# Attention and quantised feed-forward with LoRA: shared SBUF places for raw and low halves, pairs of integer weight blocks, LoRA splits on VectorE

## The chip, the cores and the metric

The kernel runs on all 8 cores of one Trainium2 chip. Each core takes two of the 16 batches; the cores share nothing. The metric is the device time in microseconds of the slowest core, median over executions.

## The reference

Each batch has 112 rows of 512. A cross-attention whose last 112 of 375 keys and values are made from the normalised rows themselves is followed by a 4-bit feed-forward net with LoRA branches:

```python
def dequant4bit(q, scale):
    return (q.astype(jnp.float32) - 7.5) * jnp.repeat(scale, BLOCK, axis=1)
...
x = x + attention(layernorm(x), mask, ctx, ctx, Wq, bq, Wk, bk, Wv, bv)
z = layernorm(x)
y1 = z @ w_up + b_up + z @ w_up_lora_a @ w_up_lora_b        # 512 -> 2048, rank 16
x2 = jax.nn.relu(y1)
y2 = x2 @ w_down + b_down + x2 @ w_down_lora_a @ w_down_lora_b
x = x + y2
```

All is float32. 112 of the 375 keys are new ones; the other 263 come from the context.

## The kernel before

Five programs are written out by hand, one for each engine, and meet through semaphores; each engine takes its rows strictly in the order written. SyncE issues every load on one queue.

To multiply float32 values, TensorE takes each operand as two halves, a rounded high part and the remainder. ScalarE makes the high half (a copy that rounds), VectorE or GpSimd the low half (raw less high), and TensorE adds three products of halves (`PASSES`). So almost every tile passes ScalarE and then VectorE or GpSimd before TensorE can take it.

The stages are: layer norm of x (statistics on VectorE, the root on GpSimd in `inv_root`), transposes, K, Q and V projections, scores, softmax, attention times values (`attend(b)`), the second layer norm (`attended`, `attended_stats`, `inv_root`, `y_apply`, which writes `x_norm`), transposes into `zT`, the product with the first LoRA matrix (`LORA_U`, stacked by `stack_low` into `u_stack`), and the feed-forward loop over 16 blocks of 128 hidden rows. In the loop, for block n:

- SyncE: `load_q(n)`, 512 KB of integer weights, up and down of one block, into one of three raw places (`q_raw`), once both of an older block are dequantised.
- VectorE: `dequantise_up(n+2)` (L589), `hid_low(n)` (L609), `dequantise_down(n+2)` (L597), `up_low(n+2)` (L602). The two dequantisations write `w_real`.
- ScalarE: `hidden(n)` (L424 and L425: bias and relu, raw and rounded), `up_high(n+2)` (L406), `down_high(n+2)` (L415).
- GpSimd: `down_low(n)` (L284) and, at fixed blocks, the low halves of the LoRA matrices (`a_low`, `b_low`) and the output bias (L324). Ahead of the loop, its first two LoRA pieces stand before the roots of the second layer norm.
- TensorE: `up(n)` (L803, 12 matmuls of 224 columns; L814, the LoRA part), then `lora_down_a(n-1)` (L822) and `down(n-1)` (L830, 6 matmuls of 512 columns). `up` waits for `up_lo`, `lora_down_a` for `hid_lo`, `down` for `down_lo`.

`keep_clock` puts matmuls of zeros into idle time; their numbers stand in `WARM`. The LoRA load is issued after the scales of the up weights and the first integer block, and SyncE waits for the low halves of the context keys before it issues the scales.

## Time and profile before

| | |
|---|---|
| median of 3 executions | 120.25 us (119.64 to 120.47) |
| span of the profiled execution, slowest core | 117.9 us |
| TensorE busy | 97.1 us, 82% |
| VectorE busy | 86.0 us, 73% |
| ScalarE busy | 54.6 us, 46% |
| GpSimd busy | 51.0 us, 43% |
| moved by DMA | 18.40 MB |

The profile page and the answers of the trace come from one execution, on its slowest core. Times are us from the start of the span. PE is TensorE, PEld its weight loads, DVE VectorE, ACT ScalarE, POOL GpSimd, SP SyncE. A row of a timeline gives start and length of an operation, its line, what it writes and reads, and in brackets how long the engine had idled and what ended that. Operations of one engine overlap a little: the next starts some 0.1 us before the one ahead of it is recorded as ended. The granted clock is that of TensorE, 1.00 being 2.4 GHz.

### The profile page before, as it was taken

How to read it: one execution, taken by the hardware profiler on the slowest of the kernel's cores; microseconds unless marked ns; L12 is line 12 of the kernel's file. 1: busy time of each engine (PE TensorE's matmuls, PEld its weight loads, DVE VectorE, ACT ScalarE, POOL GpSimd, SP SyncE). 2: the span in 40 equal slices, each digit the busy share in tenths (PEclk: the TensorE clock that was granted, in tenths of full speed). 3: DMA queues.
4: the chain of work that ended last, by engine and by line, in shares of the span. 5: the costliest groups of instructions: out<-in, count | busy, mean ns of one | idle time of the engine just before them, and what ended most of it. 6: DMA issues, size and time to landing. Idle time of an engine off the chain costs nothing.

```text
span 117.9 us, 1570 instructions; the slowest of 8 cores (114.1 to 117.9 us)
## 1 busy us (share of the span) xinstructions
PE 97.1 (82%) x556; PEld 77.8 (66%) x556; DVE 86.0 (73%) x123; ACT 54.6 (46%) x104; POOL 51.0 (43%) x42
## 2 busy tenths in 40 slices
...
GB/s 83 248 183 158 331 375 280 189 159 315 314 347 330 257 256 106 0 6 0 95 235 26 79 146 131 178 183 31 147 178 178 178 146 167 49 0 0 3 0 156
DMA packets 5991, 18.40 MB, mean 156 GB/s; under 512 B 800, under 2 KB 1024, under 8 KB 5728
## 3 DMA queue, kind: packets, MB, share of 16 engines
...
q8 instruction: 4, 0.07, 0.2%
q14 instruction: 3, 0.02, 0.1%
...
## 4 chain that ended last, share of the span: by engine, by line
PE 28%; DMA 24%; DVE 19%; POOL 7%; issue 7%; ACT 6%; SPq 5%; DVEq 1%; POOLq 0%; ACTq 0%
DMA lora_raw<-in_lora 14%; PE ps L830 11%; PE ps L803 10%; DMA kctx_raw<-in_ctx_k 10%; DVE w_real L597 5%; DVE w_real L589 4%; POOL kT L274 4%; DVE hidT L609 4%; DVE x_norm L495 3%; DVE up_w L602 3%; PE ps L822 3%; POOL lora_b_up L291 2%; ACT hid_raw L424 2%; PE ps L793 2%; ACT hidT L425 1%
## 5 line engine op out<-in xcount | busy, mean ns | idle before, releaser
L284 POOL TENSOR_TENSOR down_w<-w_real,down_w 128x512 fp32r<-128x512 f32 x16 | 24.6, 1536 | 27.1 <-ACT down_w L415 26.9
L803 PEld LDWEIGHTS ps<-xT,up_w 128*128 128x128 f32 x192 | 24.9, 202 | 4.3 <-DVE up_w L602 3.2
L803 PE MATMUL ps<-xT,up_w 128*128 128x224 f32 x192 | 25.6, 285 | 1.4 <-DVE up_w L602 1.2
L830 PE MATMUL ps<-down_w,hidT 128*112 128x512 f32 x96 | 26.1, 409 | 0.0
L609 DVE TENSOR_TENSOR hidT<-hid_raw,hidT 128x224 fp32r<-128x224 f32 x16 | 15.7, 979 | 5.3 <-ACT hidT L425 5.3
L830 PEld LDWEIGHTS ps<-down_w,hidT 128*112 128x112 f32 x96 | 16.4, 183 | 3.9
L415 ACT ACTIVATE down_w<-w_real 128x512 fp32r<-128x512 f32 x16 | 10.1, 631 | 17.8 <-DVE w_real L597 17.8
L589 DVE SCALAR_TENSOR_TENSOR w_real<-q_raw,scale_up_sb 128x512 f32<-128x512 int32 x16 | 14.2, 885 | 0.6 <-DMA q_raw<-in_q_up_down 0.6
L602 DVE TENSOR_TENSOR up_w<-w_real,up_w 128x512 fp32r<-128x512 f32 x16 | 14.0, 879 | 0.0
L597 DVE SCALAR_TENSOR_TENSOR w_real<-q_raw,scale_down_sb 128x512 f32<-128x512 int32 x16 | 13.1, 816 | 0.0
L406 ACT ACTIVATE up_w<-w_real 128x512 fp32r<-128x512 f32 x16 | 10.1, 629 | 6.3 <-DVE w_real L589 6.3
L726 PE MATMUL ps<-zeros 128*128 128x512 bf16 x26 | 9.4, 511 | 1.1 <-POOL zeros L259 1.1
L693 PE MATMUL ps<-xT,wq_split 128*128 128x224 f32 x48 | 7.2, 323 | 3.2 <-DVE wq_split L512 3.2
L274 POOL TENSOR_TENSOR kT<-kctx_raw,kT 128x1056 fp32r<-128x1056 f32 x2 | 4.9, 2454 | 10.9 <-ACT kT L361 10.9
L822 PE MATMUL ps<-hidT,lora_a_down 128*128 128x224 f32 x32 | 7.7, 323 | 2.2 <-DVE hidT L609 2.2
L693 PEld LDWEIGHTS ps<-xT,wq_split 128*128 128x128 f32 x48 | 7.1, 239 | 3.4 <-DVE wq_split L512 3.4
L424 ACT ACTIVATE hid_raw<-ps,cols_sb 128x224 f32<-128x224 f32 x16 | 6.9, 432 | 3.7 <-PE ps L814 3.7
L279 POOL TENSOR_TENSOR v_split<-v_raw,v_split 128x1024 fp32r<-128x1024 f32 x2 | 4.7, 2380 | 8.7 <-ACT v_split L370 8.7
L699 PE MATMUL ps<-ident,x_norm 112*128 112x112 f32 x16 | 3.1, 336 | 6.3 <-DVE x_norm L495 6.3
L699 PEld LDWEIGHTS ps<-ident,x_norm 112*128 112x128 f32 x16 | 2.1, 174 | 8.2 <-DVE x_norm L495 6.7
L822 PEld LDWEIGHTS ps<-hidT,lora_a_down 128*128 128x128 f32 x32 | 5.0, 196 | 3.7 <-DVE hidT L609 2.9
L425 ACT ACTIVATE hidT<-ps,cols_sb 128x224 fp32r<-128x224 f32 x16 | 7.0, 439 | 0.0
...
## 6 DMA issues: line engine op xcount, KB each, us to landing
...
```

Source lines behind the costliest of these rows:

```text
L274: pool.tensor_tensor(kT[1][:, b, :, S:KPAD], kctx_raw[:, b, :, :], raw(kT[0][:, b, :, S:KPAD]), ALU.subtract).then_inc(kctx_lo, 1)
L284: pool.tensor_tensor(down_w[n % SPLIT_SLOTS][1][:], w_real[:, n % REAL_SLOTS, 1, :], raw(down_w[n % SPLIT_SLOTS][0][:]), ALU.subtract).the ...
L406: act.activation(up_w[n % SPLIT_SLOTS][0][:].rearrange("p k h -> p (k h)"), w_real[:, n % REAL_SLOTS, 0, :], ACT.Copy).then_inc(up_hi, 1)
L415: act.activation(down_w[n % SPLIT_SLOTS][0][:], w_real[:, n % REAL_SLOTS, 1, :], ACT.Copy).then_inc(down_hi, 1)
L589: dve.scalar_tensor_tensor(w_real[:, n % REAL_SLOTS, 0, :].rearrange("p (k h) -> p k h", k=KT), q_raw[:, n % RAW_SLOTS, 0, :].rearrange("p ...
L597: dve.scalar_tensor_tensor(w_real[:, n % REAL_SLOTS, 1, :], q_raw[:, n % RAW_SLOTS, 1, :], -ZERO_POINT, scale_down_sb[:], ALU.add, ALU.mul ...
L602: dve.tensor_tensor(up_w[n % SPLIT_SLOTS][1][:].rearrange("p k h -> p (k h)"), w_real[:, n % REAL_SLOTS, 0, :], raw(up_w[n % SPLIT_SLOTS][ ...
L609: dve.tensor_tensor(hidT[1][:, n % 2, :], hid_raw[:, n % 2, :], raw(hidT[0][:, n % 2, :]), ALU.subtract).then_inc(hid_lo, 1)
L693: last = pe.matmul(dst, lhs(a, s), rhs(b, s), start=(s == 0 and (a, b) == PASSES[0]), stop=(s == steps - 1 and (a, b) == PASSES[-1]))
L803: pe.matmul(ps[:, HID[n % 2], 0:T], up_w[n % SPLIT_SLOTS][a][:, k, :], zT[b][:, k, :], start=(k == 0 and (a, b) == PASSES[0]), stop=False)
L822: mm = pe.matmul(ps[:, LORA_V, 0:T], lora_a_down[:, n, :, :, :].rearrange("p q j r -> p (q j r)"), hidT[b][:, n % 2, :], start=(n == 0 and ...
L830: mm = pe.matmul(ps[0:S, ACC[b], :], hidT[a][:, n % 2, rows_of(b)], down_w[n % SPLIT_SLOTS][c][:], start=(n == 0 and (a, c) == PASSES[0]), ...
```

## The change

- Raw, dequantised and low half of a weight share one place in SBUF: the low half is written over the raw one. The room goes to seven places for pairs of integer blocks (`pairs`, 1 MB loads, `load_q(i)` for i from 0 to 7) and eight for high halves (`highs`). Most loads no longer wait for the loop.
- Look-ahead `AHEAD` is 3 instead of 2. ScalarE's two roundings of a block become one of 1024 columns, `weights_high`. `dequantise_down(i)` does a pair. VectorE keeps the low half of the up weights (`weights_low`), GpSimd that of the down weights.
- The LoRA matrices' low halves (`a_low`, `b_low`) and the output bias (`add_bias`) move from GpSimd to VectorE. The A matrices are kept once instead of four times; `stack_high` copies the product to a second group of partitions.
- The LoRA load is issued once the K projection is done, behind the scales and the first pair. The scales of the up weights wait for nothing. Context values are loaded large parts first.
- Q has four PSUM banks, so its matmuls no longer wait for `q_low`. The exponentials stand ahead of the rounding of the context values, and both probability transposes ahead of the second V product. `up(1)` stands before `lora_up(0)`. `WARM[3]` is 8 instead of 7.

The core of the diff:

```diff
-WARM = (12, 0, 4, 7, 1, 2)
-RAW_SLOTS, REAL_SLOTS, SPLIT_SLOTS, AHEAD = 3, 2, 4, 2
+WARM = (12, 0, 4, 8, 1, 2)
+PAIR_SLOTS, HIGH_SLOTS, AHEAD = 7, 8, 3
...
+            def load_q(i):
+                if i in (2, 3):
+                    sp.wait_ge(qproj, KT)
...
+                elif i >= PAIR_SLOTS:
+                    sp.wait_ge(down_done, 2 * (i - PAIR_SLOTS) + 2)
+                slot = i % PAIR_SLOTS
+                sp.dma_start(pairs[slot][0][:].rearrange("p n w e -> p n (w e)"),
+                             q_up_down[2 * i:2 * i + 2].rearrange("n p w e -> p n (w e)")).then_inc(s_q[slot], 16)
 
             load_q(0)
-            sp.wait_ge(wk_lo, KT)
-            sp.wait_ge(wq_lo, 2)
+            sp.wait_ge(kproj, KT)
             sp.dma_start(lora_raw[:], lora).then_inc(s_lora, 16)
             load_q(1)
...
+            for b in range(NB):
+                inv_root(NB + b)
             for n in range(HT):
...
+                pool.wait_ge(w_hi, n + 1)
+                pool.tensor_tensor(w_low(n)[:, 1, :], w_real(n)[:, 1, :], raw(w_high(n)[:, 1, :]),
+                                   ALU.subtract).then_inc(down_lo, 1)
...
+            def weights_high(n):
...
                 act.wait_ge(up_real, n + 1)
...
+                act.wait_ge(down_real, n // 2 + 1)
+                act.activation(flat(w_high(n)[:]), flat(w_real(n)), ACT.Copy).then_inc(w_hi, 1)
...
             for n in range(HT):
                 hidden(n)
-                if n == 0:
-                    down_high(1)
                 if n + AHEAD < HT:
-                    up_high(n + AHEAD)
-                    down_high(n + AHEAD)
+                    weights_high(n + AHEAD)
...
+            def dequantise_down(i):
+
+                raw_tile, real, _ = pairs[i % PAIR_SLOTS]
+                dve.wait_ge(s_q[i % PAIR_SLOTS], 16 * (i // PAIR_SLOTS) + 16)
+                dve.scalar_tensor_tensor(real[:, :, 1, :], raw_tile[:, :, 1, :], -ZERO_POINT,
+                                         scale_down_sb[:].unsqueeze(1).broadcast_to([P, 2, E]),
+                                         ALU.add, ALU.mult).then_inc(down_real, 1)
...
             for n in range(HT):
-                if n + AHEAD < HT:
-                    dequantise_up(n + AHEAD)
+                ahead = n + AHEAD
                 hid_low(n)
-                if n + AHEAD < HT:
-                    dequantise_down(n + AHEAD)
-                    up_low(n + AHEAD)
+                if ahead - 1 < HT and n > 0:
+                    weights_low(ahead - 1)
+                if ahead < HT:
+                    dequantise_up(ahead)
+                    if ahead % 2 == 0:
+                        dequantise_down(ahead // 2)
+                if n == 0:
+                    weights_low(2)
+                elif n in (1, 4, 6):
+                    b_low(lora_b_up, LORA_B_UP, {1: 1, 4: 2, 6: 3}[n], H // 4, b_up_hi, 1 + (n > 1), b_up_lo)
+                elif n in (8, 9):
+                    add_bias(n - 8)
+                elif n == 10:
+                    b_low(lora_b_down, LORA_B_DOWN, 0, E, b_down_hi, 1, b_down_lo)
```

How the rows of VectorE stand in the loop. Before, from `hid_low(1)` on; `w_real` from `scale_up_sb` is `dequantise_up`, from `scale_down_sb` `dequantise_down`, `up_w` is `up_low`, `hidT1` is `hid_low`:

```order
L609 TENSOR_TENSOR hidT1_85<-hid_raw_83,hidT0_84 128x224
L597 SCALAR_TENSOR_TENSOR w_real_90<-q_raw_86,scale_down_sb_87 128x512
L602 TENSOR_TENSOR up_w3_1_102<-w_real_90,up_w3_0_101 128x512
L589 SCALAR_TENSOR_TENSOR w_real_90<-q_raw_86,scale_up_sb_112 128x512
L609 TENSOR_TENSOR hidT1_85<-hid_raw_83,hidT0_84 128x224
L597 SCALAR_TENSOR_TENSOR w_real_90<-q_raw_86,scale_down_sb_87 128x512
L602 TENSOR_TENSOR up_w0_1_96<-w_real_90,up_w0_0_95 128x512
L589 SCALAR_TENSOR_TENSOR w_real_90<-q_raw_86,scale_up_sb_112 128x512
```

Now, from `hid_low(1)` on; `w_lo` is `weights_low`, `lora_b_up` is `b_low`:

```order
L591 TENSOR_TENSOR hidT1_85<-hid_raw_83,hidT0_84 128x224
L586 TENSOR_TENSOR w_lo1_106<-w_real1_105,w_hi3_125 128x512
L572 SCALAR_TENSOR_TENSOR w_real2_108<-q_raw2_107,scale_up_sb_87 128x512
L580 SCALAR_TENSOR_TENSOR w_real2_108<-q_raw2_107,scale_down_sb_86 128x2x512
L598 TENSOR_TENSOR lora_b_up_82<-lora_raw_91,lora_b_up_82 64x512
L591 TENSOR_TENSOR hidT1_85<-hid_raw_83,hidT0_84 128x224
L586 TENSOR_TENSOR w_lo2_109<-w_real2_108,w_hi4_126 128x512
L572 SCALAR_TENSOR_TENSOR w_real2_108<-q_raw2_107,scale_up_sb_87 128x512
L591 TENSOR_TENSOR hidT1_85<-hid_raw_83,hidT0_84 128x224
```

Before, `up_low` and `dequantise_up` of the next block stood between `dequantise_down` and the next `hidT1`; now `hidT1` comes right behind the last dequantisation of an iteration, or behind `b_low`.

ScalarE in the loop, before, from `hidden(2)` on; `up_w` and `down_w` are the two roundings:

```order
L424 ACTIVATE hid_raw_83<-ps,cols_sb_50 128x224
L425 ACTIVATE hidT0_84<-ps,cols_sb_50 128x224
L406 ACTIVATE up_w0_0_95<-w_real_90 128x512
L415 ACTIVATE down_w0_0_103<-w_real_90 128x512
L424 ACTIVATE hid_raw_83<-ps,cols_sb_50 128x224
L425 ACTIVATE hidT0_84<-ps,cols_sb_50 128x224
L406 ACTIVATE up_w1_0_97<-w_real_90 128x512
```

Now, from `weights_high(5)` on, which stands behind `hidden(2)`; `w_hi` is `weights_high`, two blocks further ahead than the `hidden` behind it:

```order
L393 ACTIVATE w_hi5_127<-w_real2_108 128x1024
L401 ACTIVATE hid_raw_83<-ps,cols_sb_51 128x224
L402 ACTIVATE hidT0_84<-ps,cols_sb_51 128x224
L393 ACTIVATE w_hi6_128<-w_real3_111 128x1024
L401 ACTIVATE hid_raw_83<-ps,cols_sb_51 128x224
L402 ACTIVATE hidT0_84<-ps,cols_sb_51 128x224
L393 ACTIVATE w_hi7_129<-w_real3_111 128x1024
```

The two roundings became one, of up and down weights together, and stand one block further ahead.

VectorE around the attention before, from the evacuation of the new values of batch 0 (`v_raw`) on; `pT1` is the low half of the probabilities, `v_split1` that of the values:

```order
L539 TENSOR_TENSOR v_raw_69<-ps,rows_sb_51 112x512
L549 TENSOR_TENSOR pT1_75<-ps,pT0_74 128x336
L544 TENSOR_TENSOR v_split1_71<-v_raw_69,v_split0_70 128x512
L589 SCALAR_TENSOR_TENSOR w_real_90<-q_raw_86,scale_up_sb_112 128x512
L539 TENSOR_TENSOR v_raw_69<-ps,rows_sb_51 112x512
L549 TENSOR_TENSOR pT1_75<-ps,pT0_74 128x336
L544 TENSOR_TENSOR v_split1_71<-v_raw_69,v_split0_70 128x512
L597 SCALAR_TENSOR_TENSOR w_real_90<-q_raw_86,scale_down_sb_87 128x512
```

Now, where `v_lo` is that low half:

```order
L529 TENSOR_TENSOR pT1_76<-ps,pT0_75 128x336
L519 TENSOR_TENSOR v_raw_70<-ps,rows_sb_52 112x512
L529 TENSOR_TENSOR pT1_76<-ps,pT0_75 128x336
L572 SCALAR_TENSOR_TENSOR w_real0_102<-q_raw0_101,scale_up_sb_87 128x512
L524 TENSOR_TENSOR v_lo_71<-v_raw_70,v_hi_72 128x512
L580 SCALAR_TENSOR_TENSOR w_real0_102<-q_raw0_101,scale_down_sb_86 128x2x512
L519 TENSOR_TENSOR v_raw_70<-ps,rows_sb_52 112x512
L586 TENSOR_TENSOR w_lo0_103<-w_real0_102,w_hi0_122 128x512
L524 TENSOR_TENSOR v_lo_71<-v_raw_70,v_hi_72 128x512
```

The first dequantisation stood behind the low half of batch 0 and now stands ahead of it; the down weights of the first pair and `weights_low(0)` stand ahead of that of batch 1.

## Rows read from the trace of the kernel before

**Rows 1.** Spans of the cores: the slowest one, and the granted clock.
```profile
core 3: 117.9 us, clock 0.928
```
**Rows 2.** The chain of waits, late steps and end: start us, us, what.
```profile
24.91 16.52 DMA lora_raw<-in_lora
...
100.71 1.39 PE ps L830 x6
102.10 1.33 PE ps L803 x12
...
103.54 0.38 PE ps L822 x2
...
113.18 0.47 PE ps L845
```
**Rows 3.** Stretches: length, then busy us of PE, PEld, DVE, ACT, POOL, clock, DMA.
```profile
60.40:64.30 3.90, 2.19 (x15) 2.01 (x16) 3.90 (x4) 0.63 (x1) 3.90 (x3) 0.92 0.33 119
64.30:67.80 3.50, 3.50 (x15) 2.79 (x15) 3.33 (x4) 1.90 (x4) 2.21 (x2) 0.60 0.32 69
75.40:79.20 3.80, 3.36 (x22) 2.62 (x22) 3.80 (x4) 1.30 (x3) 3.40 (x2) 1.00 0.69 222
79.20:82.90 3.70, 3.41 (x24) 2.91 (x24) 3.47 (x6) 2.47 (x5) 1.57 (x2) 1.00 0.28 71
97.00:100.20 3.20, 3.20 (x23) 2.81 (x21) 2.97 (x5) 1.83 (x4) 1.55 (x1) 1.00 0.54 177
```
**Rows 4.** Timeline, VectorE, one late step: start, us, engine, line, operation.
```profile
102.21 1.17 DVE L609 TENSOR_TENSOR hidT<-hid_raw,hidT 128x224 fp32r<-128x224 f32 x1 [0.23 <-ACT hidT L425]
103.30 0.68 DVE L597 SCALAR_TENSOR_TENSOR w_real<-q_raw,scale_down_sb 128x512 f32<-128x512 int32 x1
103.90 0.68 DVE L602 TENSOR_TENSOR up_w<-w_real,up_w 128x512 fp32r<-128x512 f32 x1
104.51 0.68 DVE L589 SCALAR_TENSOR_TENSOR w_real<-q_raw,scale_up_sb 128x512 f32<-128x512 int32 x1
```
**Rows 5.** Timeline, ScalarE, the same step.
```profile
104.08 0.63 ACT L415 ACTIVATE down_w<-w_real 128x512 fp32r<-128x512 f32 x1 [1.37 <-DVE w_real L597]
104.61 0.43 ACT L424 ACTIVATE hid_raw<-ps,cols_sb 128x224 f32<-128x224 f32 x1
104.94 0.44 ACT L425 ACTIVATE hidT<-ps,cols_sb 128x224 fp32r<-128x224 f32 x1
```
**Rows 6.** Groups by line: operations on 1024 columns: busy us, mean ns, idle before.
```profile
L512 DVE SCALAR_TENSOR_TENSOR wv_split<-w_stage,wv_split 128x1024 fp32r<-128x1024 f32 x2 | 2.4, 1216 | 0.0
...
L351 ACT ACTIVATE wv_split<-w_stage 128x1024 fp32r<-128x1024 f32 x2 | 2.1, 1061 | 0.8 <-DMA w_stage<-in_w_qkv 0.6
```
**Rows 7.** Timeline, all engines, around the second layer norm.
```profile
37.42 0.69 DVE L589 SCALAR_TENSOR_TENSOR w_real<-q_raw,scale_up_sb 128x512 f32<-128x512 int32 x1 [0.64 <-DMA q_raw<-in_q_up_down]
...
40.20 2.32 PE L693 MATMUL ps<-v_split,pT 128*112 128x512 f32 x9 [0.74 <-issue]
...
44.37 0.16 DVE L491 TENSOR_SCALAR var_eps<-mean_var 112x1 f32<-112x1 f32 x1
...
46.88 1.26 POOL L284 TENSOR_TENSOR down_w<-w_real,down_w 128x512 fp32r<-128x512 f32 x1
46.94 3.78 DVE L495 TENSOR_SCALAR x_norm<-y,mean_var,rstd 112x512 f32<-112x512 f32 x1 [0.45 <-POOL rstd L270]
...
48.10 2.33 POOL L296 TENSOR_TENSOR lora_a_down<-lora_raw,lora_a_down 128x1024 fp32r<-128x1024 f32 x1
...
52.42 2.05 PE L793 MATMUL ps<-xT,lora_a_up 128*128 128x224 f32 x8
...
54.90 0.81 DVE L616 TENSOR_TENSOR u_stack<-ps,u_stack 32x224 fp32r<-32x224 f32 x2 [0.67 <-ACT u_stack L468]
```
**Rows 8.** Timeline, all engines, the last GpSimd subtraction.
```profile
108.00 1.29 POOL L284 TENSOR_TENSOR down_w<-w_real,down_w 128x512 fp32r<-128x512 f32 x1 [1.66 <-ACT down_w L415]
...
108.62 0.91 DVE L609 TENSOR_TENSOR hidT<-hid_raw,hidT 128x224 fp32r<-128x224 f32 x1 [0.83 <-ACT hidT L425]
```

More of the change, by code:

```diff
@@ L90, in build @@
         qT = [m.sb(f"qT{h}", [P, KT, T], F32R) for h in range(2)]
[L91 to L92 removed]
+        v_raw, v_lo = m.shared(("v_raw", "v_lo"), [P, NB, VT, E], (F32, F32R))
+        v_split = [m.sb("v_hi", [P, NB, VT, E], F32R), v_lo]
         logits = m.sb("logits", [P, NB, KPAD], F32)
@@ new lines, in build, with q_raw, w_real @@
+        assert len(pair_at) == PAIR_SLOTS and len(high_at) == HIGH_SLOTS
+        assert m.at <= nc.sbuf_usable_end, (m.at, nc.sbuf_usable_end)
+        pairs = [Map(at).shared((f"q_raw{i}", f"w_real{i}", f"w_lo{i}"), [P, 2, 2, E], (I32, F32, F32R))
+                 for i, at in enumerate(pair_at)]
+        highs = [Map(at).sb(f"w_hi{i}", [P, 2, E], F32R) for i, at in enumerate(high_at)]
+        def q_raw(n):
+            return pairs[n // 2 % PAIR_SLOTS][0][:, n % 2, :, :]
+        def w_real(n):
+            return pairs[n // 2 % PAIR_SLOTS][1][:, n % 2, :, :]
@@ L143, in build, with w_low, w_high, w_part @@
+        def w_low(n):
+            return pairs[n // 2 % PAIR_SLOTS][2][:, n % 2, :, :]
+        def w_high(n):
+            return highs[n % HIGH_SLOTS]
+        def w_part(h, n, which):
+            return (w_high(n), w_low(n))[h][:, which, :]
         ps = ctx.enter_context(nc.psum_tensor("ps", [P, 8, 512], F32))
@@ L161, in build @@
         s_scale, s_lora = sem("s_scale"), sem("s_lora")
-        s_q = [sem(f"s_q{n}") for n in range(RAW_SLOTS)]
+        s_q = [sem(f"s_q{n}") for n in range(PAIR_SLOTS)]
         s_out = sem("s_out")
@@ L248, in _ @@
             sp.dma_start(rows_sb[:, 1, :], rows[1].partition_broadcast(P)).then_inc(s_rows[1], 16)
-            for n in range(2, HT):
-                load_q(n)
+            for i in range(2, NP):
+                load_q(i)
             for b in range(NB):
@@ L447, in _ @@
             for b in range(NB):
+                exponentials(b)
+            for b in range(NB):
                 vctx_high(b)
-            for b in range(NB):
-                exponentials(b)
             p_high(0)
```

381 lines of the change are left out of this document (174 added, 207 removed).

## The prediction

> **What bounds the kernel now.** I read the spans first: the slowest core ends at 117.9 us [rows 1]. The median of the runs is 120.25 us, 2.35 us more than this span; the sum below is made in the span and the 2.35 us are added at its end. Then I followed the chain of waits. It has two parts. Up to about 54 us it goes through transfers, the LoRA load above all (issued at 24.91, landed 41.43) [rows 2]. After that comes the feed-forward loop of 16 blocks. In its late steps the chain runs on TensorE alone: 1.39 us for `down` (L830), 1.33 us for `up` (L803) and 0.38 us for `lora_down_a` (L822); from the start of `up` to that of `lora_down_a` are 1.44 us [rows 2], so a block costs 1.44 + 1.77, about 3.2 us. The stretches show the same: late blocks take 3.20 us with TensorE busy for 3.20; early ones take about 3.75 us with VectorE busy for 3.80 of 3.80 or 3.47 of 3.70 [rows 3].
>
> The reader should also see that VectorE and ScalarE form a ring of their own, and that at the end it too takes 3.2 us. In the rows of one late step, `hid_low` starts at 102.21; 1.09 us later `dequantise_down` starts (103.30) and lasts 0.68 [rows 4]; 0.10 us later ScalarE starts `down_high` (104.08), 0.53 us later `hidden` (104.61), whose second half ends at 105.38 [rows 5]; and 0.02 us later the next `hid_low` can start. Sum: 1.09 + 0.68 + 0.10 + 0.53 + 0.77 + 0.02 = 3.19 us. `up_low` and `dequantise_up` (0.68 each) do not lengthen this ring. They stand between `dequantise_down` and the next `hid_low` and run while ScalarE works [rows 4, 5]: they are its cover.
>
> **The change, part by part: the loop.** ScalarE now rounds both weights of a block in one operation, `weights_high(n+3)`, placed before `hidden(n+1)`. It needs `dequantise_up(n+3)` and, for an even index, `dequantise_down` of the pair. On VectorE those stand last in iteration n, and the next row is `hid_low(n+1)`, which needs `hidden(n+1)`. What ran under ScalarE's work is gone; everything is in series. Three blocks of look-ahead instead of two do not open this ring, because each engine still serves its rows in the order written.
>
> One turn, from one `hid_low` to the next: `hid_low` until the next VectorE operation starts 0.83 us; `weights_low` 0.60 (start to start, 103.30 to 103.90 [rows 4]); `dequantise_up` 0.68; 0.10 to ScalarE; `weights_high` until `hidden` starts 0.97; `hidden` 0.77; 0.02. That is 3.97 us for an odd index. The 0.97 is the 1.06 us of a ScalarE copy of 1024 columns [rows 6] less the overlap of about 0.10 seen in 0.63 against 0.53 [rows 5]. The 0.83 is `hid_low` beside GpSimd's subtraction when VectorE was idle at its start: 0.91 us [rows 8], less 0.08 overlap. In the new order GpSimd's `w_hi` wait ends with `weights_high`, 0.7 us before `hid_low`, so the two meet each time as they did there. For an even index the pair's `dequantise_down`, 1024 columns, comes between: VectorE's operation of that size took 1.22 us [rows 6], and `dequantise_up` then counts 0.61, so a turn is 3.97 - 0.68 + 0.61 + 1.22 = 5.12 us. Bounds: if `hid_low` never met GpSimd it would cost nearly half of the 0.68 us of 512 columns, about 0.4, and both turns fall by 0.5; if the pair cost twice 0.68, the even turn is 5.26. The mean of 4.55 us can lie between 4.0 and 4.7.
>
> From `weights_high(3)` to `weights_high(15)` are 12 turns, six of each kind: 6 x (3.97 + 5.12) = 54.5 us. TensorE needs 3.2 us in each and waits for the rest. The moved work (`b_low` four times, `add_bias` twice; four, two and one such operations were GpSimd's) follows the dequantisation on VectorE, in the 1.9 us (0.10 + 0.97 + 0.77 + 0.02) in which it waits for ScalarE; 64 x 512 and 112 x 512 have the columns of the 0.68 us operations [rows 4]. I cost it at nothing; uncovered it would be 0.6 x 6 = 3.6 us. The narrower LoRA matmuls stream the same 224 columns: nothing.
>
> **Ahead of the loop.** The integer weights now come in pairs, 1 MB each, and the first stands ahead of the LoRA load. The first 512 KB landed at about 37.4 us, when VectorE could start on them [rows 7], and the 1440 KB of LoRA 4.0 us later, at 41.43 [rows 2]: 1.4 us for each 512 KB. The earlier issue of the scales saves little while transfers queue (bounds: 0 to 1 us); I put the first pair at 38.5. `dequantise_up(0)` now stands ahead of `v_low(0)`, and `attend(0)` waits for that. Then VectorE has `v_low(0)` 0.6, the pair's `dequantise_down(0)` 1.2, and `v_low(1)` must wait for ScalarE's `weights_high(0)` and `v_high(1)`: 38.5 + 0.6 + 0.6 + 1.2 + 0.1 + 0.97 + 0.63 + 0.68 = 43.3 us for the start of `attend(1)`, against 40.20 before [rows 7]. It lasted 2.32, and the second statistics ended 2.01 us after its end (44.37 + 0.16) [rows 7]: now 47.6.
>
> Here something is won. Before, GpSimd's LoRA work stood ahead of its root and of `x_norm`: `x_norm(1)` started only at 46.94 and took 3.78 us, because GpSimd's 1.26 and 2.33 us ran first [rows 7]. Now the root follows at once: `x_norm(1)` can start at 48.2. But GpSimd's next rows are `down_low(0)` and `down_low(1)`, both ready, and meet it in the same way: 2 x 1.24 + 0.3 = 2.8 us (0.3 from the end of the second to that of `x_norm`, 50.43 to 50.72), ending at 51.0 against 50.72. The row shows the waiting VectorE operation losing twice in a row; by that the cost is 2.8. The Trainium skill (SBUF — State Buffer, section "SBUF: two separate sides") calls the pair of ports that VectorE and GpSimd share an exclusive lock, which goes to whichever starts first, for a whole instruction. By that rule `x_norm(1)` would get it after the first subtraction, and all that follows would be 1.2 us earlier. The row decides here; the other outcome is rival (b).
>
> TensorE now idles some 3 us before `attend(0)`; after a stretch in which TensorE was busy for only 2.19 of 3.90 us, the granted clock of the next was 0.60 [rows 3]. With half a clock `attend` costs up to 1.6 us more (bounds 0 and 1.6); I take 0.8. So the first LoRA matmul, at 52.42 before [rows 7], starts at 52.42 + 0.3 + 0.8 = 53.5 (bounds 50 and 55.5).
>
> From there to the end of `weights_high(3)`: 2.5 to the u stack and 0.84 for it [rows 7]; `a_low` of 256 columns 0.4; `dequantise_up(2)` 0.6; `dequantise_down(1)` 1.22; 0.10; `weights_high(2)` 0.97; `hidden(0)` 0.77; 0.02; `hid_low(0)` 0.83; `dequantise_up(3)` 0.68; 0.10; 1.06. That is 10.1 us: 63.6.
>
> **Sum.** 63.6 + 54.5 = 118.1. Then `hidden(13)` and `hid_low(13)` 1.6; `lora_down_a` and `down` 1.77; `up(15)` 1.44; twice 1.77: 8.4 us, 126.5. From the last LoRA matmul to the end of the span 117.9 - 113.2 = 4.7 [rows 1, 2]: 131.2. With 2.35: **133.6 us**, 11% more than before.
>
> **Rivals.**
> (a) The ring without the meeting with GpSimd: `hid_low` at 0.4 us, 12 x 0.5 = 6 us less, about 127.6. For it: nothing fixes the start of a subtraction to the microsecond. Against: `hid_low` took 1.17 and 0.91, not 0.4 [rows 4, 8], and the order puts the two together.
> (b) `x_norm(1)` gets the ports after one subtraction instead of two: 1.2 us less, 132.4. For it: GpSimd's second operation asks later than VectorE does. Against: 3.78 us in the row of before [rows 7]. This is the outcome of the skill's rule named above (SBUF — State Buffer).
> (c) TensorE's clock. In the loop it would idle 0.8 and 1.9 us in turn. If every second turn ran at 1.2 GHz, its work would be (3.2 + 6.4)/2 = 4.8 us a turn against 4.55: 3 us more, 136.6. For it, the 0.60 [rows 3]; against, idle time of 0.4 us a block left the clock at 1.00 [rows 3], and the ring hides an `up` that is some us late.
> (d) The other side: the loop runs at TensorE's pace. Place: the wait of `weights_high(n+3)` on ScalarE. If the deeper look-ahead kept it satisfied, all 16 blocks would take 3.2 us; the early eight took 3.75, so 8 x 0.55 = 4.4 us are won; the late start (53.5 against 52.42) gives 1.1 back: 120.25 - 4.4 + 1.1 = 117 us. It decides at a mean turn of 3.4 us: 133.6 less 12 x 1.1 is the time before. Against: ScalarE already waits 1.37 us for `w_real` in every late block [rows 5], with VectorE's cover still in place.
>
> **How the numbers follow.** My forecast holds with 0.66; (a) 0.08; (b) 0.10; (c) 0.07; (d) 0.06, and 0.03 for a turn close to the point where it decides. Its own range is 130.5 to 136: the start of the loop ±2, the turns ±0.15 x 12. The whole range reaches to (a) and (c): 127.5 to 137.5. A change of 1% is about what a measurement of this kernel tells from none. Faster 0.06, same 0.03, slower 0.91.
>
> **What would show it.** ScalarE: `weights_high` waiting for `w_real` in every block, about 2 us and more for even ones. VectorE: `hid_low` waiting for `hidden` about 1.9 us in each of 12 blocks, and lasting 0.9. TensorE: matmuls waiting in alternating gaps of 0.8 and 1.9 us until near the end. Attention: `attend(0)` held by `v_low` behind a `w_real` that waits for `q_raw`; `x_norm(1)` at 2.8 us. The forecast falls if `weights_high` finds its input ready or the pace is below 4 us a block.

## The result, and the profile after

The changed kernel takes 133.91 us (median of 4 executions, 133.14 to 134.46) against 120.03 us for the kernel before in the same comparison: ratio 1.112, interval 1.107 to 1.118. The profiled execution took 134.34 us; the span of its slowest core is 132.6 us, where [rows 1] had 117.9.

The page of the changed kernel: the head, busy times, the clock in 40 slices of 3.3 us, and the three groups of instructions that matter (busy us, mean ns | idle before, what ended it).

```profile
span 132.6 us, 1489 instructions; the slowest of 8 cores (128.3 to 132.6 us)
...
PE 100.4 (76%) x557; PEld 80.8 (61%) x557; DVE 77.1 (58%) x124; ACT 52.1 (39%) x90; POOL 33.4 (25%) x33
...
PEclk9999986999995599559599999996899999977998
...
L393 ACT ACTIVATE w_hi<-w_real 128x1024 fp32r<-128x1024 f32 x16 | 16.9, 1059 | 43.5 <-DVE w_real L580 28.8
L319 POOL TENSOR_TENSOR w_lo<-w_real,w_hi 128x512 fp32r<-128x512 f32 x16 | 20.3, 1270 | 49.3 <-ACT w_hi L393 49.3
L591 DVE TENSOR_TENSOR hidT<-hid_raw,hidT 128x224 fp32r<-128x224 f32 x16 | 13.3, 828 | 25.1 <-ACT hidT L402 25.1
```

Every engine but TensorE is busy for less time than before (VectorE 77.1 us where it was 86.0, GpSimd 33.4 where it was 51.0), and the kernel is 14 us slower. The idle time says why: ScalarE waited 43.5 us ahead of `weights_high` (L393), most of it for VectorE's `dequantise_down` (L580), and VectorE waited 25.1 us ahead of `hid_low` (L591) for ScalarE's `hidden`. Each waits for the other in turn.

The same ring as a timeline, the answer to [rows 4] and [rows 5]: VectorE from 75.97 to 84, and then ScalarE and GpSimd beside it.

```profile
75.97 0.68 DVE L572 SCALAR_TENSOR_TENSOR w_real<-q_raw,scale_up_sb 128x512 f32<-128x512 int32 x1
76.57 1.21 DVE L580 SCALAR_TENSOR_TENSOR w_real<-q_raw,scale_down_sb 128x1024 f32<-128x1024 int32 x1
79.64 0.88 DVE L591 TENSOR_TENSOR hidT<-hid_raw,hidT 128x224 fp32r<-128x224 f32 x1 [1.86 <-ACT hidT L402]
80.45 0.68 DVE L586 TENSOR_TENSOR w_lo<-w_real,w_hi 128x512 fp32r<-128x512 f32 x1
81.05 0.68 DVE L572 SCALAR_TENSOR_TENSOR w_real<-q_raw,scale_up_sb 128x512 f32<-128x512 int32 x1
81.76 0.69 DVE L598 TENSOR_TENSOR lora_b_up<-lora_raw,lora_b_up 64x512 fp32r<-64x512 f32 x1
83.53 0.89 DVE L591 TENSOR_TENSOR hidT<-hid_raw,hidT 128x224 fp32r<-128x224 f32 x1 [1.08 <-ACT hidT L402]
```

```profile
77.88 1.06 ACT L393 ACTIVATE w_hi<-w_real 128x1024 fp32r<-128x1024 f32 x1 [3.36 <-DVE w_real L580]
78.84 0.43 ACT L401 ACTIVATE hid_raw<-ps,cols_sb 128x224 f32<-128x224 f32 x1
79.17 0.44 ACT L402 ACTIVATE hidT<-ps,cols_sb 128x224 fp32r<-128x224 f32 x1
81.76 1.06 ACT L393 ACTIVATE w_hi<-w_real 128x1024 fp32r<-128x1024 f32 x1 [2.15 <-DVE w_real L572]
```

```profile
79.02 1.26 POOL L319 TENSOR_TENSOR w_lo<-w_real,w_hi 128x512 fp32r<-128x512 f32 x1 [3.82 <-ACT w_hi L393]
```

Follow one turn: `hid_low` 79.64, `weights_low` 80.45, `dequantise_up` 81.05, `weights_high` 81.76, `hidden` 82.73, `hid_low` again at 83.53. That is 3.89 us, all in series. VectorE idles 1.86 us while ScalarE works, and 1.08 us where a `b_low` fills part of it (81.76). GpSimd starts its subtraction 0.6 us ahead of `hid_low`, so `hid_low` takes 0.88.

The stretches of TensorE, the answer to [rows 3] (length; then busy us of PE, PEld, DVE, ACT, POOL; clock; DMA). First the two `attend`, then an even and an odd turn, then twelve turns, then one turn in which the clock fell, then the last blocks.

```profile
40.60:47.30 6.70, 6.66 (x18) 4.74 (x18) 5.35 (x9) 5.39 (x8) 0.43 (x1) 0.59 0.91 260
```
```profile
75.40:80.40 5.00, 3.23 (x21) 2.71 (x21) 3.14 (x5) 1.73 (x3) 1.26 (x1) 1.00 0.00 0
80.40:84.30 3.90, 3.22 (x21) 2.71 (x21) 2.79 (x5) 1.74 (x3) 1.27 (x1) 1.00 0.01 4
```
```profile
65.50:119.70 54.20, 42.12 (x260) 35.77 (x259) 35.91 (x48) 20.80 (x37) 15.27 (x13) 0.94 0.06 20
```
```profile
88.60:92.50 3.90, 2.92 (x12) 2.41 (x13) 2.78 (x4) 1.70 (x4) 1.23 (x2) 0.74 0.00 0
```
```profile
119.00:121.60 2.60, 2.60 (x16) 2.60 (x15) 1.49 (x2) 0.70 (x3) 1.27 (x1) 0.57 0.00 0
```

TensorE works 3.2 us of the two turns shown and waits for the rest; over the twelve turns it is busy for 42.1 of 54.2 us. `hid_low(1)` starts at 65.54 and `hid_low(13)` at 119.74: twelve turns in 54.2 us.

The stretch ahead of the loop, the answer to [rows 7], from the timeline of all engines.

```profile
39.24 0.69 DVE L572 SCALAR_TENSOR_TENSOR w_real<-q_raw,scale_up_sb 128x512 f32<-128x512 int32 x1 [2.78 <-DMA q_raw<-in_q_up_down]
39.85 0.68 DVE L524 TENSOR_TENSOR v_lo<-v_raw,v_hi 128x512 fp32r<-128x512 f32 x1
...
40.64 0.74 PE L702 MATMUL ps<-v_hi,pT 128*112 128x512 f32 x1 [4.45 <-issue]
...
47.14 0.40 PE L702 MATMUL ps<-v_hi,pT 128*112 128x512 f32 x1
...
49.81 0.15 DVE L471 TENSOR_SCALAR var_eps<-mean_var 112x1 f32<-112x1 f32 x1
...
50.80 2.48 POOL L319 TENSOR_TENSOR w_lo<-w_real,w_hi 128x512 fp32r<-128x512 f32 x2
...
50.86 2.70 DVE L475 TENSOR_SCALAR x_norm<-y,mean_var,rstd 112x512 f32<-112x512 f32 x1 [0.44 <-POOL rstd L297]
...
55.26 0.97 PE L804 MATMUL ps<-xT,lora_a_up 128*32 128x224 f32 x4
```

VectorE waits 2.78 us for the first pair of integer weights (39.24) with `v_low(0)` behind it, so TensorE stands still for 4.45 us. The two `attend` then last from 40.64 to 47.54, 6.9 us, where one took 2.32 before [rows 7]. The mean granted clock from 40.60 to 47.30 was 0.59: 0.51 up to 46.20, and 1.00 from there on. `x_norm(1)` takes 2.70 us beside two subtractions of GpSimd.

### The profile page after: what moved, and what is told of

Same layout as the page of the kernel before. It is cut to its first block and busy times, and to the rows that moved or that the text cites. A ratio compares the mean times of both kernels' runs of the same rounds, so it can differ in the third digit from the quotient of the medians.

```text
span 132.6 us, 1489 instructions; the slowest of 8 cores (128.3 to 132.6 us)
## 1 busy us (share of the span) xinstructions
PE 100.4 (76%) x557; PEld 80.8 (61%) x557; DVE 77.1 (58%) x124; ACT 52.1 (39%) x90; POOL 33.4 (25%) x33
## 5 line engine op out<-in xcount | busy, mean ns | idle before, releaser
L393 ACT ACTIVATE w_hi<-w_real 128x1024 fp32r<-128x1024 f32 x16 | 16.9, 1059 | 43.5 <-DVE w_real L580 28.8
L319 POOL TENSOR_TENSOR w_lo<-w_real,w_hi 128x512 fp32r<-128x512 f32 x16 | 20.3, 1270 | 49.3 <-ACT w_hi L393 49.3
L591 DVE TENSOR_TENSOR hidT<-hid_raw,hidT 128x224 fp32r<-128x224 f32 x16 | 13.3, 828 | 25.1 <-ACT hidT L402 25.1
L814 PE MATMUL ps<-xT,w_hi 128*128 128x224 f32 x128 | 25.8, 302 | 0.0
L814 PEld LDWEIGHTS ps<-xT,w_hi 128*128 128x128 f32 x128 | 23.9, 222 | 1.8
L839 PE MATMUL ps<-w_hi,hidT 128*112 128x512 f32 x64 | 24.3, 421 | 0.0
L814 PE MATMUL ps<-xT,w_lo 128*128 128x224 f32 x64 | 19.0, 298 | 0.0
L814 PEld LDWEIGHTS ps<-xT,w_lo 128*128 128x128 f32 x64 | 14.0, 219 | 0.0
L839 PEld LDWEIGHTS ps<-w_hi,hidT 128*112 128x112 f32 x64 | 11.9, 186 | 3.0
L839 PE MATMUL ps<-w_lo,hidT 128*112 128x512 f32 x32 | 13.5, 422 | 0.0
L586 DVE TENSOR_TENSOR w_lo<-w_real,w_hi 128x512 fp32r<-128x512 f32 x16 | 10.9, 680 | 0.6 <-ACT w_hi L393 0.6
L580 DVE SCALAR_TENSOR_TENSOR w_real<-q_raw,scale_down_sb 128x1024 f32<-128x1024 int32 x8 | 9.7, 1212 | 0.0
L306 POOL TENSOR_TENSOR v_lo<-v_raw,v_hi 128x1024 fp32r<-128x1024 f32 x2 | 4.7, 2391 | 10.1 <-ACT v_hi L355 10.1
## 6 DMA issues: line engine op xcount, KB each, us to landing
wq_raw<-in_w_qkv SPq DMA_DIRECT2D x2, 512.0 KB, 10.7
```

The source lines that it names most:

```text
L319: pool.tensor_tensor(w_low(n)[:, 1, :], w_real(n)[:, 1, :], raw(w_high(n)[:, 1, :]), ALU.subtract).then_inc(down_lo, 1)
L393: act.activation(flat(w_high(n)[:]), flat(w_real(n)), ACT.Copy).then_inc(w_hi, 1)
L580: dve.scalar_tensor_tensor(real[:, :, 1, :], raw_tile[:, :, 1, :], -ZERO_POINT, scale_down_sb[:].unsqueeze(1).broadcast_to([P, 2, E]), ALU ...
L586: dve.tensor_tensor(w_low(n)[:, 0, :], w_real(n)[:, 0, :], raw(w_high(n)[:, 0, :]), ALU.subtract).then_inc(w_lo, 1)
L591: dve.tensor_tensor(hidT[1][:, n % 2, :], hid_raw[:, n % 2, :], raw(hidT[0][:, n % 2, :]), ALU.subtract).then_inc(hid_lo, 1)
L814: pe.matmul(ps[:, HID[n % 2], 0:T], w_part(a, n, 0)[:, k * P:(k + 1) * P], zT[b][:, k, :], start=(k == 0 and (a, b) == PASSES[0]), stop=False)
```

## Experiments

The theory tested is the prediction's: the order on VectorE (dequantisation for block n+3 directly ahead of `hid_low(n+1)`) and on ScalarE (`weights_high(n+3)` directly ahead of `hidden(n+1)`) makes a serial ring. Its rivals: the pace has another cause (shared ports with GpSimd, the pair of blocks rounded at once, the depth of look-ahead, the clock), or the loss lies ahead of the loop.

| run | edit | median us | ratio to before, interval |
|---|---|---|---|
| e1_cover | dequantisation ahead of `hid_low` | 121.22 | 1.013 (1.008 to 1.018) |
| e2_swap | dequantisation ahead of `weights_low` | 125.69 | 1.049 (1.039 to 1.060) |
| e3_attend | attention in the order of before | 130.93 | 1.089 (1.077 to 1.100) |
| e4_pool_later | GpSimd waits for `hid_low` | 140.57 | 1.171 (1.161 to 1.181) |
| e5_depth4 | look-ahead 4 | 133.66 | 1.116 (1.107 to 1.126) |
| e6_no_gpsimd | VectorE subtracts both halves | 131.20 | 1.098 (1.089 to 1.106) |
| e7_hold | GpSimd starts behind both roots | 131.27 | 1.099 (1.092 to 1.106) |
| e8_before_order | kernel before, new order on VectorE | 133.73 | 1.120 (1.109 to 1.131) |
| e9_best | e1, e3, e7, e10, one `b_low` and `dequantise_up(2)` earlier | 116.97 | 0.977 (0.968 to 0.986) |
| e10_cover_late | e1, three extras at the end | 118.92 | 0.994 (0.989 to 0.999) |
| e11_b_after_z | e9, two `b_low` behind `z_low` | 116.13 | 0.962 (0.957 to 0.968) |

**e1_cover.** The dequantisation goes back ahead of `hid_low`, where it runs while ScalarE does `hidden`.

```diff
+                if ahead < HT:
+                    dequantise_up(ahead)
+                    if ahead % 2 == 0:
+                        dequantise_down(ahead // 2)
                 hid_low(n)
                 if ahead - 1 < HT and n > 0:
                     weights_low(ahead - 1)
-                if ahead < HT:
-                    dequantise_up(ahead)
-                    if ahead % 2 == 0:
-                        dequantise_down(ahead // 2)
```


> Edit: in VectorE's loop the dequantisation of block n+3 stands ahead of hid_low(n) again, not behind it. Nothing else differs from the changed kernel, and no work is added or taken away. Theory (the ring of VectorE and ScalarE, 4.55 us a turn, is what paces the loop): the dequantisation runs under ScalarE's work, the loop falls to VectorE's own work with GpSimd's port time or TensorE's 3.2 us, about 3.35 us a turn, so 12 x 1.2 = 14 us less: about 119.5 us (117 to 122). Rival (the fused rounding of 1024 columns or the depth of look-ahead paces the loop, whatever the order on VectorE): no change beyond 1 us, 133 to 135 us.

Measured 121.22 us: by the medians 12.7 us of the 13.9 come back with one move of code. In its waits the idle time of `hid_low` falls from 25.1 to 8.3 us.

```profile
DVE hidT L591 <- ACT hidT L402: 8.3, 8, 2.6
```

The rest is in its timeline of VectorE:

```profile
76.35 1.67 DVE L598 TENSOR_TENSOR lora_b_up<-lora_raw,lora_b_up 64x512 fp32r<-64x512 f32 x1
78.05 0.69 DVE L572 SCALAR_TENSOR_TENSOR w_real<-q_raw,scale_up_sb 128x512 f32<-128x512 int32 x1
78.66 1.22 DVE L580 SCALAR_TENSOR_TENSOR w_real<-q_raw,scale_down_sb 128x1024 f32<-128x1024 int32 x1
79.80 0.39 DVE L591 TENSOR_TENSOR hidT<-hid_raw,hidT 128x224 fp32r<-128x224 f32 x1
```

In these rows VectorE has no gap, and over the 13 turns from 61.42 to 105.91 it is busy for 41.8 of 44.5 us: it sets the pace now, at 3.42 us a block. The `b_low` that cost nothing in the ring has lost its cover, and beside GpSimd's subtraction it takes 1.67 us.

**e2_swap.** Only `weights_low` moves, behind the dequantisation.

```diff
                 hid_low(n)
-                if ahead - 1 < HT and n > 0:
-                    weights_low(ahead - 1)
                 if ahead < HT:
                     dequantise_up(ahead)
                     if ahead % 2 == 0:
                         dequantise_down(ahead // 2)
+                if ahead - 1 < HT and n > 0:
+                    weights_low(ahead - 1)
```


> Edit: only weights_low(n+2) moves, from between hid_low(n) and the dequantisation to behind it. Theory (ring): weights_low leaves the ring and becomes cover; a turn falls by its 0.60 us to 3.3 and 4.5 us, mean 3.95, so 12 x 0.6 = 7.2 us less: about 126.7 us (125.5 to 128). If instead the total of VectorE's work sets the pace, the order within an iteration cannot matter: 133 to 135 us.

125.69 us. The prediction gives `weights_low` 0.60 us a turn; its own timeline has the shorter turns:

```profile
79.95 0.93 DVE L591 TENSOR_TENSOR hidT<-hid_raw,hidT 128x224 fp32r<-128x224 f32 x1 [0.48 <-ACT hidT L402]
...
84.49 0.90 DVE L591 TENSOR_TENSOR hidT<-hid_raw,hidT 128x224 fp32r<-128x224 f32 x1 [1.28 <-ACT hidT L402]
...
87.84 0.91 DVE L591 TENSOR_TENSOR hidT<-hid_raw,hidT 128x224 fp32r<-128x224 f32 x1 [0.52 <-ACT hidT L402]
```

4.54 and 3.35 us, where the changed kernel has 5.11 and 3.89: each fell by 0.57 and 0.54 us, close to the 0.60 of the term taken out. The twelve turns take 47.1 us (64.34 to 111.48) instead of 54.2. That is 7.1 of the 8.2 us between the medians, as expected; where the last 1.1 us come from stays open.

**e3_attend.** The loop stays; the dequantisation goes behind the first statistics, `weights_low(0)` and `dequantise_up(1)` behind the last `y_apply`, and ScalarE's `weights_high(0)` behind `v_high(1)`.

```diff
-            p_low(1)
-            dequantise_up(0)
             v_low(0)
-            dequantise_down(0)
+            p_low(1)
             v_evacuate(1)
-            weights_low(0)
             v_low(1)
-            dequantise_up(1)
             attended(0)
             attended_stats(0)
+            dequantise_up(0)
+            dequantise_down(0)
             attended(1)
             attended_stats(1)
             y_apply(0)
             y_apply(1)
+            weights_low(0)
+            dequantise_up(1)
```


> Edit: around the attention, dequantise_up(0) and dequantise_down(0) stand behind the first batch's statistics, weights_low(0) and dequantise_up(1) behind y_apply(1), and ScalarE's weights_high(0) behind v_high(1). The loop is untouched. Theory (attend is held by a dequantisation that waits for the 1 MB pair): attend(0) starts near 36.5 instead of 40.6 us, without the 4.5 us gap on TensorE and with a full clock; x_norm(1) meets one GpSimd subtraction instead of two (1.5 us instead of 2.7). The first LoRA matmul comes about 5 us earlier, the time falls to about 129 us (127.5 to 130.5). Rival (the LoRA load, landed at about 43 us, and ScalarE's 4 us of rounding behind it hold the second layer norm anyway): at most 1 to 2 us less, 132 to 133 us.

130.93 us, between the two expectations. `v_low(0)` took 2.25 us there (35.95 to 38.20), beside GpSimd's subtraction of the context values (35.28, 2.38 us), which the expected 36.5 left out. In its trace `attend(0)` starts at 38.31 and both are done at 43.0, at a granted clock of 1.00: 4.7 us where the changed kernel took 6.9. The second statistics end at 46.16 instead of 49.96. Of these 3.8 us only 3.5 reach the first LoRA matmul (51.76 against 55.26), though `x_norm(1)` was a further 1.2 us shorter, because `z_high` now stands behind `weights_high(1)`, which waits for `dequantise_up(1)` and so keeps `z_high` until 50.74:

```profile
49.78 1.06 ACT L393 ACTIVATE w_hi<-w_real 128x1024 fp32r<-128x1024 f32 x1 [1.40 <-DVE w_real L572]
```

The loop kept its turns. So this order around the attention is worth 3.0 us by the medians, a fifth of the loss.

**e4_pool_later.** GpSimd subtracts behind `hid_low` instead of beside it.

```diff
                 pool.wait_ge(w_hi, n + 1)
+                if n > 2:
+                    pool.wait_ge(hid_lo, n - 1)
```


> Edit: GpSimd's subtraction of block n waits, for n over 2, for hid_low(n-2) as well, so it no longer starts with ScalarE's hidden but behind hid_low. Same work. Theory (GpSimd's 1.25 us holds the ports from its start, and half of it lies in VectorE's idle time now): hid_low falls from 0.9 to 0.4 us, but weights_low or the dequantisation, which are in the ring too, lose up to 1.25 us instead: a turn is 0.6 to 0.7 us longer, 12 x 0.65 = 8 us more, about 141.5 us (138 to 143). Rival (the two only need to be kept apart at hid_low; the other VectorE operations do not meet GpSimd): 12 x 0.5 = 6 us less, about 128 us.

140.57 us. The meeting doesn't go away, it moves to a larger operation of the ring. Its VectorE and GpSimd:

```profile
81.79 0.39 DVE L593 TENSOR_TENSOR hidT<-hid_raw,hidT 128x224 fp32r<-128x224 f32 x1 [1.86 <-ACT hidT L404]
82.09 0.68 DVE L588 TENSOR_TENSOR w_lo<-w_real,w_hi 128x512 fp32r<-128x512 f32 x1
82.70 1.78 DVE L574 SCALAR_TENSOR_TENSOR w_real<-q_raw,scale_up_sb 128x512 f32<-128x512 int32 x1
```
```profile
82.32 1.61 POOL L321 TENSOR_TENSOR w_lo<-w_real,w_hi 128x512 fp32r<-128x512 f32 x1 [4.08 <-DVE hidT L593]
```

`hid_low` falls to 0.39, `dequantise_up` rises from 0.68 to 1.78. Net +0.6 a turn: 4.49 and 5.71 us (81.79, 86.28, 91.99).

**e5_depth4.** `AHEAD` 4 and one more block ahead of the loop, the same order inside.

```diff
-PAIR_SLOTS, HIGH_SLOTS, AHEAD = 7, 8, 3
+PAIR_SLOTS, HIGH_SLOTS, AHEAD = 7, 8, 4
```


> Edit: look-ahead 4 instead of 3 in the changed kernel, same order within an iteration. Theory (depth does not open the ring, since dequantise_up(n+4) is still the row right ahead of hid_low(n+1) and weights_high(n+4) right ahead of hidden(n+1)): the turns stay at about 3.9 and 5.1 us; one block moves from the ring to the end, where TensorE needs 3.2 us for it, and one rounding more (1 us) stands ahead of hidden(0): the time stays within 1.5 us, 132.5 to 135 us. Rival (a deeper look-ahead hides the waits): the loop at about 3.4 us a block, 118 to 124 us.

133.66 us: unchanged. `hid_low` starts at 76.68, 80.57 and 85.68, turns of 3.89 and 5.11 us. One more block of look-ahead does nothing to the order in which each engine serves its rows.

**e6_no_gpsimd.** VectorE subtracts 1024 columns of every block and GpSimd none; TensorE no longer waits for GpSimd's half.

```diff
-                dve.tensor_tensor(w_low(n)[:, 0, :], w_real(n)[:, 0, :], raw(w_high(n)[:, 0, :]),
+                dve.tensor_tensor(flat(w_low(n)), flat(w_real(n)), raw(flat(w_high(n)[:])),
                                   ALU.subtract).then_inc(w_lo, 1)
```


> Edit: GpSimd subtracts nothing in the loop; VectorE's weights_low takes the up and the down half in one operation of 1024 columns. Theory (GpSimd's subtraction lies in the ring through the ports, for the 0.5 us by which hid_low is longer): hid_low falls from 0.9 to 0.4 us, weights_low rises from 0.6 to about 1.14 us start to start, so a turn stays the same within 0.1 us; x_norm(1) falls from 2.7 to 0.55 us, 2.1 us less, and weights_low(0) and (1) cost 0.5 each more: 131 to 134 us. Rival (GpSimd's work spares VectorE's): 12 x 0.55 = 6.5 us more less 2.1, about 138 us.

131.20 us: VectorE does GpSimd's subtractions as well as its own, and the kernel is faster. Three rows of its VectorE, ahead of the loop and in it:

```profile
51.64 0.55 DVE L473 TENSOR_SCALAR x_norm<-y,mean_var,rstd 112x512 f32<-112x512 f32 x1 [0.45 <-POOL rstd L297]
...
77.92 0.39 DVE L589 TENSOR_TENSOR hidT<-hid_raw,hidT 128x224 fp32r<-128x224 f32 x1 [1.86 <-ACT hidT L400]
78.23 1.22 DVE L584 TENSOR_TENSOR w_lo<-w_real,w_hi 128x1024 fp32r<-128x1024 f32 x1
```

`weights_low` costs 0.54 more, `hid_low` 0.49 less, and the turns stay at 3.93 and 5.15 us (77.92, 81.85, 87.00). In this ring GpSimd's share of the subtraction is worth nothing; what is won comes ahead of the loop, where `x_norm(1)` takes 0.55 us instead of 2.70.

**e7_hold.** That gain alone: GpSimd begins its subtractions only after the second root and `x_norm`.

```diff
+            pool.wait_ge(norm, 2 * NB)
             for n in range(HT):
                 pool.wait_ge(w_hi, n + 1)
```


> Edit: GpSimd waits for both norms of the second layer norm before its first subtraction of down weights. Theory (x_norm(1) is held by two subtractions in a row): x_norm(1) takes 0.55 instead of 2.7 us, the first LoRA matmul comes 2.1 us earlier, the two subtractions then meet weights_low(1) or b_low, which have some time: about 132 us (131 to 133). Rival (what follows is held by the meeting just as long, or by the LoRA rounding): within 0.7 us of the changed kernel, 133.2 to 134.6.

131.27 us, 2.6 less than the changed kernel by the medians; `x_norm(1)` takes 0.55 there too.

**e8_before_order.** The kernel before, with nothing but the new order on VectorE: no shared buffers, no joined rounding, look-ahead 2.

```diff
             for n in range(HT):
-                if n + AHEAD < HT:
-                    dequantise_up(n + AHEAD)
                 hid_low(n)
+                if n > 0 and n + 1 < HT:
+                    up_low(n + 1)
                 if n + AHEAD < HT:
+                    dequantise_up(n + AHEAD)
                     dequantise_down(n + AHEAD)
-                    up_low(n + AHEAD)
```


> Edit in the kernel before, nothing of the change but the order of VectorE's loop: hid_low(n), up_low(n+1), dequantise_up(n+2), dequantise_down(n+2), instead of dequantise_up(n+2), hid_low(n), dequantise_down(n+2), up_low(n+2). Places, loads, look-ahead 2 and the two separate roundings stay. Theory (the order alone makes the loss): a turn is hid_low 0.83 + up_low 0.60 + 0.60 + 0.68 + 0.10 + 0.53 + 0.79 + 0.02 = 4.15 us in place of 3.75 in the early and 3.2 in the late blocks; 14 turns, about 9 us more: 129 us (126.5 to 131.5). Rival (the loss needs the fused rounding, the pairs or the shared places): 119.5 to 121.5 us.

133.73 us, beyond the expected range on the slow side. The late turns take 4.14 us, where 4.15 was expected:

```profile
99.42 0.90 DVE L609 TENSOR_TENSOR hidT<-hid_raw,hidT 128x224 fp32r<-128x224 f32 x1 [1.44 <-ACT hidT L425]
...
103.56 0.91 DVE L609 TENSOR_TENSOR hidT<-hid_raw,hidT 128x224 fp32r<-128x224 f32 x1 [1.44 <-ACT hidT L425]
```

Three of the earlier ones are longer (6.91, 5.24 and 5.87 us), which the expectation left out: in the old kernel the LoRA and bias work is GpSimd's, and in these three it falls on VectorE operations of the ring (in the first of them `up` was slow as well, 2.90 us for its 12 matmuls). The turn of 5.87 us:

```profile
86.51 1.29 POOL L291 TENSOR_TENSOR lora_b_down<-lora_raw,lora_b_down 64x512 fp32r<-64x512 f32 x1
86.60 1.75 DVE L602 TENSOR_TENSOR up_w<-w_real,up_w 128x512 fp32r<-128x512 f32 x1
```

The order by itself, with these meetings, costs the old kernel 12%, as much as the whole change.

**e10_cover_late.** e1, with both `add_bias` and the `b_low` of the down side behind blocks 12 to 14, where no dequantisation is left.

```diff
-                elif n in (8, 9):
-                    add_bias(n - 8)
-                elif n == 10:
+                elif n in (12, 13):
+                    add_bias(n - 12)
+                elif n == 14:
```


> Edit: e1_cover with add_bias at blocks 12 and 13 and the last b_low at block 14 instead of 8, 9 and 10. Theory (with the ring open VectorE's own sum paces the loop, so the moved LoRA and bias work, free in the changed kernel, now costs its time, with 1.7 us where it meets GpSimd): the three operations cost about 1.7 + 0.6 + 1.7 us in e1_cover, most of which goes: 118.3 us (117.2 to 119.8). Rival (they lie in VectorE's idle time there too): 120.5 to 122 us, as e1_cover.

118.92 us, 2.3 less than e1 by the medians. In the traces the four turns from `hid_low(8)` to `hid_low(12)` take 14.51 us in e1 (88.84 to 103.35), with the three operations in them, and 12.70 here (89.44 to 102.14). So the moved work costs 0.6 us each by the turns, 0.8 by the medians, once the ring is gone.

**e9_best and e11_b_after_z.** All remedies together: the loop of e10, the attention of e3, the hold of e7, and one `b_low` taken out of the loop to a place ahead of it, beside the one that stood there. `dequantise_up(2)` comes ahead of the u stack, `dequantise_down(1)` right behind it. e9 put both `b_low` ahead of `z_low`:

```diff
+            b_low(lora_b_up, LORA_B_UP, 0, H // 4, b_up_hi, 1, b_up_lo)
+            b_low(lora_b_up, LORA_B_UP, 1, H // 4, b_up_hi, 1, b_up_lo)
             for b in range(NB):
                 z_low(b)
-            b_low(lora_b_up, LORA_B_UP, 0, H // 4, b_up_hi, 1, b_up_lo)
```


> The changed kernel with what the runs so far point to: the dequantisation of block n+3 ahead of hid_low(n) (e1_cover), the order around the attention (e3_attend), GpSimd held until both norms (e7_hold), add_bias and the last b_low in blocks 12 to 14, where nothing is dequantised, two b_low in the wait for the z halves, and dequantise_up(2) ahead of the u stack. Theory (the terms add, since each lies in another stretch of the same chain): 121.2 of e1_cover, less 3.0 (e3_attend), 2.6 (e7_hold), 2.9 (the loop from 3.42 to TensorE's 3.2 us a block) and 1: about 112 us (110 to 114.5), 7% less than the kernel before. Rival (the LoRA load, landed at 43 us, and ScalarE's 4 us behind it hold the second layer norm as soon as the rest is gone, and VectorE's loop stays above TensorE's pace): 115 to 118 us.

116.97 us: the rival's number, not the 112 expected. Its loop does reach 3.2 us a block (6.35 us for each two, 86.28 to 92.63). What is missing lies ahead of the loop: `hid_low(0)` starts at 60.08, against 61.42 in e1, where 5.6 us earlier was expected (3.0 and 2.6). In its VectorE rows both `b_low` meet the two held-back subtractions, and `z_low` waits behind them:

```profile
48.56 3.33 DVE L599 TENSOR_TENSOR lora_b_up<-lora_raw,lora_b_up 64x512 fp32r<-64x512 f32 x2
51.93 1.16 DVE L558 TENSOR_TENSOR xT<-ps,xT 128x448 fp32r<-128x448 f32 x2
```

e11 puts both behind `z_low` and `weights_low(1)`:

```diff
-            b_low(lora_b_up, LORA_B_UP, 0, H // 4, b_up_hi, 1, b_up_lo)
-            b_low(lora_b_up, LORA_B_UP, 1, H // 4, b_up_hi, 1, b_up_lo)
             for b in range(NB):
                 z_low(b)
             weights_low(1)
+            b_low(lora_b_up, LORA_B_UP, 0, H // 4, b_up_hi, 1, b_up_lo)
+            b_low(lora_b_up, LORA_B_UP, 1, H // 4, b_up_hi, 1, b_up_lo)
```

> Edit to e9_best: the two b_low pieces of the LoRA matrix stand behind the two z_low and weights_low(1) instead of ahead of them. Theory (in e9_best they took 3.3 us because each met one of GpSimd's two held-back subtractions, and both z halves waited behind them): z_low starts at about 50 instead of 51.9 us, b_low takes 0.6 each, the first LoRA matmul comes 2 us earlier: about 115 us (114 to 116.2). Rival (TensorE, at half its clock there, or the LoRA rounding on ScalarE sets that stretch): within 0.7 us of e9_best, 116.3 to 117.7 us.

Measured 0.962 of the kernel before (116.13 us; before is 120.81 in that comparison), against 0.977 for e9. This is the fastest version of the study. Both `b_low` together take 1.29 us in it. The stretch from the end of the second statistics to `hid_low(0)` takes 12.0 us on all eight cores, where e9 has 13.5 to 14.5. From 66 us on TensorE hardly waits:

```profile
53.96 1.29 DVE L599 TENSOR_TENSOR lora_b_up<-lora_raw,lora_b_up 64x512 fp32r<-64x512 f32 x2
```
```profile
66.00:98.00 32.00, 30.77 (x210) 26.85 (x209) 30.21 (x36) 16.67 (x30) 14.93 (x10) 1.00 0.11 34
```

VectorE is busy for 30.21 of these 32.00 us: both engines are nearly full, where the changed kernel left each idle for 12 us and more of 54. Something is still open ahead of the loop: the stretch from the end of `x_norm(1)` to the first LoRA matmul takes 3.2 us here and 1.3 in e7. e11 has `dequantise_up(1)` behind `y_apply(1)`, as e3 has and e7 has not, and `z_high` waits for it through `weights_high(1)`. No run has e11 without that.

## Why the prediction was right, and where it was not

The forecast of 133.6 us held (133.91), and the ring was its cause, as forecast. Not every term was right; some misses cancel.

- **The ring (54.5 us).** Measured 54.2 for the same twelve turns, 3.9 and 5.1 us in turn. e1 opens it, e2 shortens it by the term it takes out, e8 makes it in the old kernel, and e5 shows that one more block of look-ahead leaves it as it is.
- **`hid_low` beside GpSimd (0.83).** It lasts 0.88 us in the timeline above. Rival (a) had the meeting absent. e4 and e6 show that its absence wouldn't have brought 6 us by itself: the 0.5 us goes to another operation of the ring.
- **Moved work at nothing.** Right, and right for the reason given: in the ring `b_low` costs nothing; without it e1 and e10 show a price of 0.6 to 0.8 us each, where 0.6 was named for the uncovered case.
- **First LoRA matmul at 53.5: the term that failed.** It started at 55.26. The first pair came 0.7 us later than the 38.5 assumed. The half clock was put at 0.8 us; from the pair's start to the second statistics the sum had 38.5 to 47.6 and 0.8, 9.9 us, and the trace has 39.24 to 49.96, 10.7. So it cost 1.6, the upper bound, of which the prediction took half; the clock was down over most of both (6.9 us against 4.7 at full clock in e3). 0.4 of the 1.6 lie between the recorded end of `attend(1)`, 47.54, and VectorE's first row on it, 48.08, where 0.1 passed before; ends of matmuls are modelled, so this may be TensorE's too. The last 0.2 lies between the statistics and the end of `x_norm(1)`.
- **`x_norm(1)` at 2.8 us.** Measured 2.70, beside two subtractions of GpSimd. Rival (b) did not come.
- **From there to `weights_high(3)` (10.1).** 9.57 measured: `weights_high(3)` ended at 64.83.
- **Rival (c), the clock.** It did fall in the loop, to 0.74 in the stretch from 88.60, but `hid_low` came at 88.64 and 92.58 all the same: TensorE had time to spare in that turn, as (c)'s own counter-argument said. Only in the last blocks, behind the ring, did it reach the end: 0.57 in the stretch from 119.00. In the chain that ended last, `up(14)` took 2.44 us and `lora_down_a(13)` started at 121.58, 0.95 us after the end of `hid_low(13)` (119.74 and 0.89):

```profile
119.02 2.44 PE ps L814 x12
...
121.58 0.21 PE ps L831 x2
```

From `hid_low(13)` to the last LoRA matmul (127.81) took 8.1 us instead of 7.6. The tail is not longer by the whole 0.95, because `lora_down_a` took 0.21 us where the sum had 0.38: the narrower LoRA matmuls, costed at nothing, give 0.17 us back in each of the last three blocks.
- **Rival (d).** Excluded: the turns take 3.9 and 5.1 us, and `weights_high` waits 2.15 and 3.36 us for its input. About 3.2 us a block appear only in e9, e10 and e11, where the order is another.
- **From span to median (2.35).** The profiled span is 132.6, 1.4 above the 131.2 forecast; the median is only 1.3 above that span. The start (+1.8), the two stretches up to the ring's end (-0.5 and -0.3), the tail (+0.5) and this offset (-1.05) nearly cancel. That the forecast and the result are only 0.3 us apart is therefore partly luck.
